# Routing for a mixture-of-experts block on one core: router weights stationary and 512 tokens moving, with the logits' quadrants copied by ScalarE and turned by VectorE

## The chip, the cores and the metric

The kernel runs on one core of one Trainium2 chip. The metric is device time in microseconds (us) of one execution. The profile shows one further execution, with TensorE (PE; its weight loads are PEld), VectorE (DVE), ScalarE (ACT), GpSimd (POOL) and the DMA queues.

## The reference

2048 tokens of 128 features pass a mixture of eight experts (top two of eight) with a shared expert, and then a sparse feed-forward block (top four of sixteen blocks). The result is added to the input.

```python
# first part, x: (2048, 128)
logits = (x @ wt.T + repeat(g @ wg.T)) / 2          # (2048, 8), g: one condition of 64 a sequence of 128
scores = softmax(logits); w, idx = top_k(scores, 2); w = w / sum(w)
y = sum_k w_k * (leaky(x @ w_gate[idx_k]) * (x @ w_up[idx_k])) @ w_down[idx_k]
y = y + (leaky(x @ sw_gate) * (x @ sw_up)) @ sw_down
...
# second part
prob = softmax(y @ w_router + b_router); mask = top_k(prob, 4) as 0/1 over 16 blocks
h = relu(y @ w1.T + b1)                              # 512 hidden, 16 blocks of 32
out = x + (h * mask) @ w2.T + b2
```

## The kernel before

Everything is kept feature by token: 128 features on the partitions, tokens along the free dimension, in four groups of 512 tokens (`g` or `f`, 0 to 3). A matmul of 128x128 weights against 512 tokens fills one PSUM bank. Each operand is split into a high and a low fp32r part, and a product is three matmuls (high times high, low times high, high times low), L880 to L882.

For a group the stages are: `gate(g, c)` and `up(g, c)` for c = 0 (shared expert) and 1 to 4 (expert pairs); `gates` (leaky relu, ScalarE) and `times_up` (VectorE, L578); `weight(g, c)`, a matmul that spreads the routing weights of the tokens over the rows of an expert pair; `times_weight` (VectorE, L586); `h_high` (ScalarE) and `h_low` (GpSimd, L234), the two parts of h; `down(g, c)`, which sums five products in `y_bank`; `y_high` (ScalarE) and `y_low` (VectorE, L590). Then for the second block `router2(g)`, `pick(g, 0..11)` on VectorE (softmax, top four, penalty), `exp2` and `pen_rows` on ScalarE, `ffn_up(f, c)`, `penalise(f, c)` (a matmul that adds minus a huge number where a block is not chosen), `relus`, `relu_low`, `ffn_down(f, c)` and `result(f)`.

The first routing is computed in two parts, group 0 alone and groups 1 to 3 together: `route_group` and `route_condition` on TensorE, `route(part, 0..20)` on VectorE with `exp1` on ScalarE, `turn_weights(g)` (VectorE transpose, L569) and `spread_weights(g)` (GpSimd, L249). `weight(g, 1)` waits for the last of these.

Nothing decides the order at run time. Each engine has its own program, a list of such calls written out by hand, and works it off in order; semaphores tie the engines together. An instruction that waits therefore holds all that stands behind it on its engine.

In both routers the 128 tokens of a tile are the stationary operand and the router's weights (16 or 32 columns with the high and low parts side by side, then 8 or 16) move. That gives logits with tokens on the partitions, as VectorE needs them. A further small matmul of ones adds the condition, or the bias.

Of the kernel before, what the change touches and what calls it, by code (L numbers as in the profile page):

```python
# [32 lines left out]
def build(nc: bass.Bass, x_t, w_in, w_down, w1_t, w2_t, small, select, out):  # L33
# [4 lines left out]
    with ctx:  # L38
# [3 lines left out]
        def sem(name):  # L42
# [10 lines left out]
        wt_sb, wr_sb, b2_sb = small_sb[:, WT:WR], small_sb[:, WR:B2], small_sb[:, B2:WG]  # L53
        wg_sb, cond_sb = small_sb[:, WG:COND], small_sb[:, COND:BR]
# [17 lines left out]
        b1_hi = sb("b1_hi", [128, HID], f32r)  # L72
# [11 lines left out]
        ones = sb("ones", [128, 128], f32r)  # L84
# [6 lines left out]
        l1, d1, e1, e1b, v1, v3, second, wun = (  # L91
            sb(n, [128, TILES, E]) for n in ("l1", "d1", "e1", "e1b", "v1", "v3", "second", "wun"))
# [16 lines left out]
        first, v2, wgt = (scratch(at_wide + i * TILES * E, TILES, E) for i in range(3))  # L109
# [103 lines left out]
        def _(pool):  # L213
# [1048 lines left out]
```

## Time and profile before

| | |
|---|---|
| median of 3 runs | 91.85 us (91.77 to 92.07) |
| the profiled execution | 92.07 us, of which the span of the profile is 90.3 |
| TensorE busy | 85.3 us, 94% of the span, 392 matmuls |
| VectorE | 64.3 us, 71% |
| ScalarE | 47.2 us, 52% |
| GpSimd | 43.1 us, 48% |
| granted TensorE clock | 1.00 |

Durations of matmuls overlap in the profile: a matmul's pace is read from the starts of two that follow each other, not from its duration. The busy shares are means over stages; what one stage waits for is read from its own rows.

### The profile page before, as it was taken

Reading aid. Unit: us, or ns where it says so; the run is one execution under the profiler, and the core shown is the slowest. Engines: PE = TensorE matmul, PEld = TensorE weight load, DVE = VectorE, ACT = ScalarE, POOL = GpSimd, SP = SyncE. Lnnn points to the kernel's source line nnn. Section 1 sums busy time; section 2 is a strip of 40 time slices with the busy share of each in tenths; the row PEclk is TensorE's granted clock in tenths of the full one; section 3 lists DMA queues with packets and bytes.
Section 4 is the critical chain, followed back from the end, with each engine's and each line's share of the span. In section 5 each row is a group of like instructions: output and inputs, shape, how many; then the busy total and the mean of one; then the engine's idle time right before and its main releaser. Section 6 shows DMA issues by size and latency. Waiting matters only on the chain.

```text
span 90.3 us, 1336 instructions
## 1 busy us (share of the span) xinstructions
PE 85.3 (94%) x392; PEld 68.5 (76%) x392; DVE 64.3 (71%) x207; ACT 47.2 (52%) x97; POOL 43.1 (48%) x48
## 2 busy tenths in 40 slices
PE   5999999799999999999999999999999999999950
PEld 4748979568878987888889888888788888887830
DVE  0048389998997788788764789674999538872970
ACT  0566396064788214489972560457674624337600
POOL 7319598439589954919997550005573000000000
PEclk9999999999999999999999999999999999999999
DMA  0899920000000000000000000000003003000024
GB/s 27 193 367 403 405 111 0 0 0 11 0 0 0 0 0 0 0 0 4 0 0 7 0 0 0 0 0 0 4 0 118 5 0 116 0 0 0 0 82 151
DMA packets 2742, 4.52 MB, mean 50 GB/s; under 512 B 432, under 2 KB 1328, under 8 KB 2736
## 3 DMA queue, kind: packets, MB, share of 16 engines
q1 hardware_dynamic: 2160, 4.00, 12.5%
q10 hardware_dynamic: 576, 0.45, 1.7%
q8 instruction: 3, 0.05, 0.3%
q14 instruction: 3, 0.02, 0.1%
HBM read 3.40 MB, written 1.05 MB: 49 GB/s over the span
## 4 chain that ended last, share of the span: by engine, by line
PE 78%; DMA 8%; DVE 5%; SPq 2%; ACT 2%; issue 1%; DVEq 0%
PE bank L880 13%; PE bank L882 12%; PE bank L881 12%; DMA x_raw<-x_t 8%; PE bank L984 5%; PE bank L978 5%; PE bank L979 5%; PE bank L968 4%; PE bank L1027 4%; PE bank L1040 4%; PE bank L1046 4%; PE bank L1041 4%; PE bank L891 2%; PE bank L886 2%; DVE den L535 1%; SPq L191 1%
## 5 line engine op out<-in xcount | busy, mean ns | idle before, releaser
L234 POOL TENSOR_TENSOR h_lo<-h,h_hi 128x512 fp32r<-128x512 f32 x19 | 24.4, 1298 | 14.7 <-ACT h_hi L343 14.6
L334 ACT ACTIVATE act_g<-bank 128x512 f32<-128x512 f32 x20 | 11.8, 594 | 8.8 <-PE bank L882 8.4
L880 PE MATMUL bank<-x_hi,win_hi 128*128 128x512 f32 x36 | 14.6, 407 | 0.5 <-DVE gu L578 0.5
L595 DVE SCALAR_TENSOR_TENSOR r_lo<-bank,r_hi 128x512 fp32r<-128x512 f32 x16 | 10.7, 681 | 5.0 <-ACT r_hi L371 5.0
L882 PE MATMUL bank<-x_lo,win_hi 128*128 128x512 f32 x36 | 14.1, 392 | 0.0
L881 PE MATMUL bank<-x_hi,win_lo 128*128 128x512 f32 x36 | 14.1, 391 | 0.0
L343 ACT ACTIVATE h_hi<-h 128x512 fp32r<-128x512 f32 x20 | 12.3, 626 | 2.8 <-DVE h L586 2.7
L586 DVE TENSOR_TENSOR h<-bank,gu 128x512 f32<-128x512 f32 x16 | 11.0, 687 | 3.0 <-PE bank L968 2.8
L371 ACT ACTIVATE r_hi<-bank 128x512 fp32r<-128x512 f32 x16 | 9.0, 597 | 7.3 <-PE bank L1027 7.1
L578 DVE TENSOR_TENSOR gu<-bank,act_g 128x512 f32<-128x512 f32 x16 | 10.8, 675 | 0.1
L880 PEld LDWEIGHTS bank<-x_hi,win_hi 128*128 128x128 f32 x36 | 6.8, 188 | 2.8 <-issue 1.2
L882 PEld LDWEIGHTS bank<-x_lo,win_hi 128*128 128x128 f32 x36 | 6.8, 188 | 1.6
L984 PE MATMUL bank<-h_lo,wdn_hi 128*128 128x512 f32 x20 | 7.9, 395 | 0.0
L978 PE MATMUL bank<-h_hi,wdn_hi 128*128 128x512 f32 x20 | 7.9, 394 | 0.0
L979 PE MATMUL bank<-h_hi,wdn_lo 128*128 128x512 f32 x20 | 7.9, 394 | 0.0
L881 PEld LDWEIGHTS bank<-x_hi,win_lo 128*128 128x128 f32 x36 | 6.8, 188 | 1.3
L968 PE MATMUL bank<-w_row,sel_w 128*128 128x512 f32 x16 | 6.5, 405 | 0.0
L880 PE MATMUL bank<-y_hi,w_hi 128*128 128x512 f32 x16 | 6.4, 400 | 0.0
L1040 PE MATMUL bank<-r_hi,w_hi 128*128 128x512 f32 x16 | 6.4, 398 | 0.0
L882 PE MATMUL bank<-y_lo,w_hi 128*128 128x512 f32 x16 | 6.3, 394 | 0.0
L881 PE MATMUL bank<-y_hi,w_lo 128*128 128x512 f32 x16 | 6.3, 394 | 0.0
L1041 PE MATMUL bank<-r_hi,w_lo 128*128 128x512 f32 x16 | 6.3, 393 | 0.0
(114 smaller groups left out, 160.0 us busy)
## 6 DMA issues: line engine op xcount, KB each, us to landing
x_raw<-x_t SPq DMA_DIRECT2D x4, 256.0 KB, 6.5
sel_sb<-select SPq DMA_DIRECT2D x1, 768.0 KB, 7.1
out<-x_raw SPq DMA_DIRECT2D x3, 256.0 KB, 2.0
w_raw<-w_t SPq DMA_DIRECT2D x2, 256.0 KB, 7.7
win_raw<-w_in ACTq DMA_DIRECT2D x3, 128.0 KB, 4.8
wdn_raw<-w_down SPq DMA_DIRECT2D x1, 320.0 KB, 7.5
win_raw<-w_in SPq DMA_DIRECT2D x2, 128.0 KB, 4.5
out<-x_raw SPq DMA_DIRECT2D x2, 128.0 KB, 1.9
```

The lines of the kernel that those rows point to most:

```text
L234: p.tensor_tensor(h_lo[g % 2][:, c, :], h[g % 2][:, c, :], h_hi[g % 2][:, c, :].bitcast(f32), ALU.subtract).then_inc(h_lo_ready, 1)
L334: a.activation(act_g[:, c, :], g_bank(g, c)[:, :], ACT.Prelu, alpha=LEAK).then_inc(gate_ready, 1)
L343: a.activation(h_hi[g % 2][:, c, :], h[g % 2][:, c, :], ACT.Copy).then_inc(h_hi_ready, 1)
L578: v.tensor_tensor(h[g % 2][:, c, :] if c == 0 else gu[g % 2][:, c - 1, :], u_bank(g, c)[:, :], act_g[:, c, :], ALU.mult).then_inc(gu_done, 1)
L586: v.tensor_tensor(h[g % 2][:, c, :], w_bank[:, :], gu[g % 2][:, c - 1, :], ALU.mult).then_inc(h_done, 1)
L595: v.scalar_tensor_tensor(r_lo[:, c, :], z_bank(f, c)[:, :], 0.0, r_hi[:, c, :].bitcast(f32), ALU.max, ALU.subtract).then_inc(r_lo_ready, 1)
L880: t_.matmul(dst, w_hi, m_hi, start=True, stop=False)
L881: t_.matmul(dst, w_lo, m_hi, start=False, stop=False)
L882: return t_.matmul(dst, w_hi, m_lo, start=False, stop=stop)
L978: t_.matmul(y_bank[:, :], wdn_hi[:, at], h_hi[g % 2][:, c, :], start=(c == 0), stop=False)
L979: t_.matmul(y_bank[:, :], wdn_lo[:, at], h_hi[g % 2][:, c, :], start=False, stop=False)
L984: last = t_.matmul(y_bank[:, :], wdn_hi[:, at], h_lo[g % 2][:, c, :], start=False, stop=(c == MC - 1))
```

## The change

Both routers now hold the router's weights still and let 512 tokens of a group move. The weights are repeated in the four quadrants of the columns (`wt_hl`, `wr_hl` are [128, 4, 32], each quadrant with the high and the low part), so that every quadrant of 32 output partitions holds the same logits of all 512 tokens. ScalarE copies from quadrant q the 32-token pieces q, q+4, ... of the tokens (`own_logits1(g)`, `own_logits2(g)`; four activations each, the second with the bias as a [32, 1] operand), and VectorE turns each 32x32 block (`turn_logits1(g)`, and the new first step of `pick(g, 0)`). After that tokens are on the partitions as before. The condition is one float32 matmul for all sixteen tiles into the scratch part of bank 7 (`give_condition`, tile `given`), and `route(part, 0)` adds it and the two parts of the logits in two additions instead of one reduction. `bias()`, `tile_logits_hi`, `tile_logits_lo` and `route_condition` are gone.

The turned logits take the memory of `w_turn` and `spare`, so `b1_high` waits for the routing's last weights. Some buffers of the routing are shared. `down(g, 0)` and the last `ffn_down_hi` now wait for `own2_ready` (ScalarE's copy) where they waited for the first step of `pick`. The written order of all four engines is new.

```diff
+            def own_logits1(g):
+                act.wait_ge(logit1_ready, g + 1)
+                logits = l1_bank(g).rearrange("p (t r) -> p t r", t=TG)
+                to = own1[:, g * TG * Q:(g + 1) * TG * Q].rearrange("p (t r) -> p t r", t=TG)
+                for q in range(QUADS):
+                    last = a.activation(to[quadrant(q), :, :], logits[quadrant(q), :, quadrant(q)], ACT.Copy)
+                last.then_inc(own1_ready, 1)
+
+            def own_logits2(g):
+                act.wait_ge(logit2_ready, g + 1)
+                if g > 1:
+                    act.wait_ge(tok2_ready, g - 1)
+                logits = y_bank.rearrange("p (t r) -> p t r", t=TG)
+                for q in range(QUADS):
+                    last = a.activation(own2[g % 2][quadrant(q), :, :], logits[quadrant(q), :, quadrant(q)], ACT.Identity,
+                                        bias=br_sb[quadrant(q), :])
+                last.then_inc(own2_ready, 1)
...
                 if n == 0:
-                    dve.wait_ge(logit1_ready, part + 1)
-                    v.reduce_sum(l1[:, ts, :], logits(L1_BANKS[part], 0, tiles, E).rearrange("p t s e -> p t e s"),
-                                 AX.X).then_inc(step1, 1)
+                    dve.wait_ge(tok1_ready, 1 if part == 0 else GROUPS)
+                    dve.wait_ge(given_ready, 1)
+                    v.tensor_tensor(v2[:, ts, :], given[:, ts, :], tok1[:, ts, 0:E], ALU.add).then_inc(step1, 1)
+                    after(1)
+                    v.tensor_tensor(l1[:, ts, :], v2[:, ts, :], tok1[:, ts, E:2 * E], ALU.add).then_inc(step1, 1)
...
+            def turn_logits1(g):
+                dve.wait_ge(own1_ready, g + 1)
+                v.transpose(tok1[:, g * TG:(g + 1) * TG, :].rearrange("p t e -> p (t e)"),
+                            own1[:, g * TG * Q:(g + 1) * TG * Q]).then_inc(tok1_ready, 1)
...
                 if n == 0:
-                    dve.wait_ge(logit2_ready, g + 1)
-                    v.reduce_sum(l2[:, :, :], logits(y_bank, 0, TG, NB).rearrange("p t s e -> p t e s"), AX.X)\
-                        .then_inc(step2, 1)
+                    dve.wait_ge(own2_ready, g + 1)
+                    v.transpose(tok2.rearrange("p t e -> p (t e)"), own2[g % 2].rearrange("p t r -> p (t r)"))\
+                        .then_inc(tok2_ready, 1)
+                    dve.wait_ge(tok2_ready, g + 1)
+                    v.reduce_sum(l2[:, :, :], tok2.rearrange("p t (s e) -> p t e s", s=2), AX.X).then_inc(step2, 1)
...
-            def route_group(part, g):
+            def route_group(g):
                 pe.wait_ge(x_hi_ready, g + 1)
...
+                if g > 1:
+                    pe.wait_ge(own1_ready, g - 1)
+                t_.matmul(l1_bank(g)[:, :], flat(wt_hl), group(x_hi, g), start=True, stop=False)
+                t_.matmul(l1_bank(g)[:, :], flat(wt_hl), group(x_lo, g), start=False, stop=True).then_inc(logit1_ready, 1)
+
+            def give_condition():
+                pe.wait_ge(ones_ready, 1)
+                pe.wait_ge(bdiag_ready, 1)
+                t_.matmul(given, ones[:, :], bdiag[:, :, :], start=True, stop=True).then_inc(given_ready, 1)
...
                 if c == 0 and g:
-                    pe.wait_ge(step2, STEPS2 * (g - 1) + 1)
+                    pe.wait_ge(own2_ready, g)
...
-                for t in range(TG):
-                    tile_logits_hi(y_bank, NB, t, t, y_hi[g % 2], wr_hl)
-                for t in range(TG):
-                    tile_logits_lo(y_bank, NB, t, t, y_lo[g % 2], wr_hl)
-                t_.matmul(logits(y_bank, 0, TG, NB)[:, :, 0, :], ones[:, :],
-                          br_hl[:, :].unsqueeze(1).to_broadcast([128, TG, NB]),
-                          start=False, stop=True, skip_group_check=True).then_inc(logit2_ready, 1)
+                t_.matmul(y_bank[:, :], flat(wr_hl), y_hi[g % 2][:, :], start=True, stop=False)
+                t_.matmul(y_bank[:, :], flat(wr_hl), y_lo[g % 2][:, :], start=False, stop=True).then_inc(logit2_ready, 1)
```

VectorE's list at the start of the routing of group 0, before (L492 is `route(0, 0)`, L578 `times_up`):

```order
L671 TENSOR_TENSOR wt_hl<-small_sb,wt_hl 128x8
L578 TENSOR_TENSOR h<-bank,act_g 128x512
L492 TENSOR_REDUCE l<-bank 128x32
L496 TENSOR_REDUCE bank<-l 128x4
L499 TENSOR_TENSOR d<-l,bank 128x32
L504 SCALAR_TENSOR_TENSOR v<-d,bank 128x32
L508 TENSOR_REDUCE bank<-v 128x4
L511 TENSOR_TENSOR bank<-v,bank 128x32
L515 TENSOR_REDUCE z<-e 128x4
```

And now (L605 is the turn of the logits, L527 and L529 the two additions, L619 `times_up`, bank2 that of `times_up(0, 1)`):

```order
L619 TENSOR_TENSOR h0<-bank1,act_g 128x512
L605 STREAM_TRANSPOSE spare<-w_turn 128x128
L527 TENSOR_TENSOR bank7<-bank7,spare 128x32
L529 TENSOR_TENSOR l1<-bank7,spare 128x32
L744 COPY bank7<-small_sb 128x8
L532 TENSOR_REDUCE bank7<-l1 128x4
L535 TENSOR_TENSOR d1<-l1,bank7 128x32
L540 SCALAR_TENSOR_TENSOR v1<-d1,bank7 128x32
L544 TENSOR_REDUCE bank7<-v1 128x4
L619 TENSOR_TENSOR gu0<-bank2,act_g 128x512
L547 TENSOR_TENSOR bank7<-v1,bank7 128x32
```

The routing begins with a turn and two additions, and `times_up(0, 1)`, which stood behind the whole routing of group 0, now stands inside it; `times_up(0, 2)` and `times_up(0, 3)` follow further on, still ahead of `turn_weights(0)`.

ScalarE's list in the same place, before (L315 `x_high`, L319 `win_high`, L334 `gates`, L328 `exp1(0)`):

```order
L319 ACTIVATE win_hi<-win_raw 128x256 x4
L334 ACTIVATE act_g<-bank 128x512
L315 ACTIVATE x_hi<-x_raw 128x512 x2
L319 ACTIVATE win_hi<-win_raw 128x256
L334 ACTIVATE act_g<-bank 128x512
L328 ACTIVATE e<-d 128x32
```

And now (L335 is `own_logits1(0)`, L319 `x_high`, L323 `win_high`, L356 `gates`, L350 `exp1(0)`):

```order
L323 ACTIVATE win_hi<-win_raw 128x256 x4
L356 ACTIVATE act_g<-bank 128x512
L335 ACTIVATE w_turn<-bank5 32x128 x4
L319 ACTIVATE x_hi<-x_raw 128x512
L356 ACTIVATE act_g<-bank 128x512
L323 ACTIVATE win_hi<-win_raw 128x256
L350 ACTIVATE e<-d 128x32
```

The four copies stand ahead of `x_high(1)`, and `x_high(2)` has moved behind `exp1(0)`.

TensorE's list at the end, before (L1027 `penalise`, L880 to L882 `ffn_up`, L1040 and L1041 the high part of `ffn_down`; pen_row1 belongs to group 3, bank2 is that of `ffn_up(3, 3)`):

```order
L1027 MATMUL bank4<-pen_row1,sel_p 128x512
L1027 MATMUL bank5<-pen_row1,sel_p 128x512
L1027 MATMUL bank1<-pen_row1,sel_p 128x512
L880 MATMUL bank2<-y_hi1,w1_hi 128x512
L881 MATMUL bank2<-y_hi1,w1_lo 128x512
L882 MATMUL bank2<-y_lo1,w1_hi 128x512
L1027 MATMUL bank2<-pen_row1,sel_p 128x512
L1040 MATMUL bank6<-r_hi,w2_hi 128x512
L1041 MATMUL bank6<-r_hi,w2_lo 128x512
```

And now (L1056 `penalise`, L1069 and L1070 the high part of `ffn_down`, L1075 the low part of `ffn_down(2, 3)`):

```order
L1075 MATMUL bank7<-r_lo,w2_hi 128x512
L1056 MATMUL bank4<-pen_row1,sel_p 128x512
L1056 MATMUL bank5<-pen_row1,sel_p 128x512
L1056 MATMUL bank1<-pen_row1,sel_p 128x512
L1056 MATMUL bank2<-pen_row1,sel_p 128x512
L1069 MATMUL bank6<-r_hi,w2_hi 128x512
L1070 MATMUL bank6<-r_hi,w2_lo 128x512
```

`ffn_up(3, 3)` has moved from between the last penalties to an earlier place. Between `router2(3)` and `penalise(3, 0)` stand now `ffn_up(2, 3)`, `ffn_down(1, 3)`, `ffn_up(3, 2)`, `penalise(2, 3)`, `ffn_up(3, 3)`, `ffn_down(2, 0)`, `ffn_up(3, 1)`, `ffn_down(2, 1)`, `ffn_down(2, 2)`, `ffn_up(3, 0)` and `ffn_down(2, 3)`: 31 matmuls.

## Rows read from the trace of the kernel before

**Rows 1.** The page: span, TensorE's busy time, the chain by engine.
```profile
span 90.3 us, 1336 instructions
...
PE 85.3 (94%) x392; PEld 68.5 (76%) x392; DVE 64.3 (71%) x207; ACT 47.2 (52%) x97; POOL 43.1 (48%) x48
...
PE 78%; DMA 8%; DVE 5%; SPq 2%; ACT 2%; issue 1%; DVEq 0%
```
**Rows 2.** Busy time by stretch: width, then each engine's time and instructions, clock.
```profile
16.60:32.20 15.60, 15.60 (x71) 12.27 (x72) 13.79 (x39) 8.74 (x16) 12.21 (x10) 1.00 0.01 2
```
**Rows 3.** Timeline of TensorE (start, duration, both us) around `router2(0)`.
```profile
30.48 0.51 PE L886 MATMUL bank<-wr_hl,y_hi 128*128 128x32 f32 x4
...
31.40 0.47 PE L880 MATMUL bank<-x_hi,win_hi 128*128 128x512 f32 x1
31.71 0.39 PE L881 MATMUL bank<-x_hi,win_lo 128*128 128x512 f32 x1
...
32.17 0.40 PE L880 MATMUL bank<-y_hi,w_hi 128*128 128x512 f32 x1
```
**Rows 4.** Timeline of TensorE around the first router and `weight(0, 1)`.
```profile
9.20 0.51 PE L886 MATMUL bank<-wt_hl,x_hi 128*128 128x16 f32 x4
...
11.12 0.48 PE L931 MATMUL bank<-x_lo,win_hi 128*128 128x512 f32 x1
11.44 0.40 PE L936 MATMUL bank<-x_hi,win_lo 128*128 128x512 f32 x1
...
13.95 0.51 PE L886 MATMUL bank<-wt_hl,x_hi 128*128 128x16 f32 x4
...
15.65 0.44 PE L912 MATMUL bank<-bdiag,ones 128*128 128x96 f32 x2
16.59 0.47 PE L880 MATMUL bank<-x_hi,win_hi 128*128 128x512 f32 x1 [0.51 <-DVE gu L578]
...
18.08 0.50 PE L968 MATMUL bank<-w_row,sel_w 128*128 128x512 f32 x1
```
**Rows 5.** Timeline of VectorE: router weights, routing of group 0, its turn, `y_low(0)`.
```profile
7.43 0.67 DVE L671 TENSOR_TENSOR wt_hl<-small_sb,wt_hl 128x8 fp32r<-128x8 f32 x1
...
10.43 0.22 DVE L492 TENSOR_REDUCE l<-bank 128x32 f32<-128x64 f32 x1 [1.68 <-PE bank L912]
...
13.15 1.22 DVE L535 TENSOR_SCALAR den<-den 128x4 f32<-128x4 f32 x1
...
16.58 0.31 DVE L569 STREAM_TRANSPOSE w_turn<-w_tok 128x128 f32<-128x128 f32 x1
...
29.22 0.69 DVE L590 TENSOR_TENSOR y_lo<-bank,y_hi 128x512 fp32r<-128x512 f32 x1 [0.56 <-ACT y_hi L349]
```
**Rows 6.** Timeline of GpSimd: `x_low(3)` and `spread_weights(0)`.
```profile
13.05 1.28 POOL L218 TENSOR_TENSOR x_lo<-x_raw,x_hi 128x512 fp32r<-128x512 f32 x1
...
16.97 1.06 POOL L249 TENSOR_TENSOR w_row<-w_turn,small_sb 128x512 fp32r<-128x512 f32 x1 [1.41 <-DVE w_turn L569]
```
**Rows 7.** Groups by line and shape: busy us, mean ns, idle before.
```profile
L363 ACT ACTIVATE pen_row<-pen_turn 32x128 fp32r<-32x128 f32 x16 | 4.9, 306 | 1.8 <-DVE pen_turn L658 1.7
```
**Rows 8.** Timeline of ScalarE: `x_high(1)`, `x_high(2)`, the last four relus.
```profile
7.85 0.62 ACT L315 ACTIVATE x_hi<-x_raw 128x512 fp32r<-128x512 f32 x1
10.39 0.63 ACT L315 ACTIVATE x_hi<-x_raw 128x512 fp32r<-128x512 f32 x1 [1.91 <-DMA x_raw<-x_t]
...
82.90 2.06 ACT L371 ACTIVATE r_hi<-bank 128x512 fp32r<-128x512 f32 x4 [0.59 <-PE bank L1027]
```
**Rows 9.** Timelines of VectorE and TensorE at the end.
```profile
77.28 0.21 DVE L625 TENSOR_REDUCE z<-e 128x4 f32<-128x64 f32 x1
...
79.79 0.31 DVE L658 STREAM_TRANSPOSE pen_turn<-pen_tok 128x128 f32<-128x128 f32 x1
...
82.47 0.86 PE L1027 MATMUL bank<-pen_row,sel_p 128*128 128x512 f32 x3
...
85.92 1.08 PE L1046 MATMUL bank<-r_lo,w_hi 128*128 128x512 f32 x4
```

More of the change, by code:

```diff
@@ L18 @@
 LEAK = 0.01
-WT, WR, B2, WG, COND, BR, BR_LAST, EYE, QUAD, IOTA, SMALL_COLS = (
-    sum((E, NB, 1, E, B, NB, NB, B, 4, E)[:i]) for i in range(11))
+WT, WR, B2, BR, WG, COND, EYE, QUAD, IOTA, SMALL_COLS = (
+    sum((E, NB, 1, 1, E, B, B, 4, E)[:i]) for i in range(10))
 Q = 32
@@ L464, in _ @@
             relus(2, 1)
+            relus(2, 2)
+            own_logits2(3)
             exp2(3)
-            relus(2, 2)
             relus(2, 3)
@@ L721, in _ @@
             route(0, 4)
+            times_up(0, 1)
             route(0, 5)
@@ L1119, in _ @@
             gate(2, 3)
-            down(1, 1)
+            down(1, 2)
             weight(1, 4)
-            down(1, 2)
+            gate(2, 4)
             up(2, 3)
             weight(2, 1)
-            gate(2, 4)
+            down(1, 3)
             up(2, 4)
+            weight(2, 2)
+            down(1, 4)
+            gate(3, 0)
+            up(3, 0)
+            weight(2, 3)
             penalise(0, 0)
-            weight(2, 2)
-            down(1, 3)
+            up(3, 1)
+            router2(1)
@@ L1130, in _ @@
+            gate(3, 1)
             penalise(0, 1)
-            gate(3, 0)
-            down(1, 4)
-            up(3, 0)
-            ffn_up(0, 2)
-            ffn_up(0, 3)
-            weight(2, 3)
-            router2(1)
-            penalise(0, 2)
-            gate(3, 1)
+            up(3, 2)
             weight(2, 4)
             down(2, 0)
+            ffn_up(0, 2)
+            penalise(0, 2)
+            down(2, 1)
+            weight(3, 1)
+            ffn_down(0, 0)
+            ffn_up(0, 3)
@@ L1156, in _ @@
+            gate(3, 3)
+            weight(3, 2)
+            ffn_down(0, 3)
+            ffn_up(1, 0)
+            down(3, 0)
+            penalise(1, 0)
+            down(3, 1)
+            weight(3, 3)
             ffn_up(1, 1)
-            router2(2)
-            ffn_down(0, 1)
-            penalise(1, 0)
             penalise(1, 1)
-            weight(3, 3)
-            ffn_down(0, 2)
             up(3, 4)
-            ffn_down(0, 3)
             gate(3, 4)
-            down(3, 0)
+            ffn_up(1, 2)
@@ L1167, in _ @@
+            ffn_down(1, 0)
+            weight(3, 4)
             ffn_up(1, 3)
-            ffn_up(1, 2)
             penalise(1, 2)
```

409 lines of the change are left out of this document (197 added, 212 removed).

## Prediction

> **What bounds the kernel now.** I read the page first: TensorE is busy 85.3 of 90.3 us and the chain that ended last is 78% TensorE [rows 1]. Then the timeline of TensorE alone: from 16.59 us on one matmul starts as soon as its place in the stream comes, until the last four at 85.92 [rows 4, 9]. The pace is read from there. After the first second router comes the row at 32.17 [rows 3], and the row of the last four begins at 85.92 [rows 9]. Between them stand 219 matmuls of 512 columns and three more second routers. With 1.00 us for each router (below) that leaves (85.92 - 32.17 - 3.00) / 219 = 0.232 us a matmul. So whatever leaves TensorE's stream shortens the kernel, unless a wait grows in its place. VectorE is the engine nearest to that: between 16.6 and 32.2 us it works 13.79 of 15.60 us [rows 2].
>
> The profiled execution took 92.07 us and the three runs have a median of 91.85. I sum against 92.07 and take 0.22 off at the end.
>
> **What TensorE loses and gains.** A second router is four tiles by 16 or 32 columns twice, and a bias matmul. It starts at 30.48 and the next full matmul at 31.40; that one's successor comes 0.31 later, 0.08 above the pace [rows 3]: 1.00 us for nine small matmuls, 0.11 each, although they stream almost nothing. Now it is two matmuls of 512 columns, 0.46. Four of them: 4 x 0.54 = 2.1 us less.
>
> The first router takes 9.20 to 11.12 plus 0.09 (groups 0 and 1, with the first condition matmul), and 13.95 to about 16.0 (groups 2 and 3, the second condition matmul at 15.65 and its end) [rows 4]: 4.0 us. Now it is eight matmuls of 512 columns, 1.86, and one plain float32 product of 128 columns for the condition. Its nearest row is the 96-column one, 0.44 for its two halves [rows 4]; I take 0.30. So 4.0 - 2.2 = 1.8 us less. Besides, TensorE waits 0.51 us before 16.59 for `times_up(0, 1)`, behind the routing on VectorE [rows 4]. Without any new wait the gain would be 2.1 + 1.8 + 0.5 = 4.4 us.
>
> **The start, stage by stage.** The new stream puts waits in other places.
> - `router1_high` now stands ahead of `x0_low`, `router1_low` ahead of `condition`. I take 0.25 us for the first and up to 0.67 for the second, the duration of L671 today [rows 5]. `route_group(0)` then starts at about 7.5 us.
> - From there TensorE has 0.46 (route), 1.62 (seven `first` matmuls), 0.30 (condition) and 15 matmuls up to `up(0, 3)`: 13.4. With `route_group(1)`, `up(0, 4)`, `gate(1, 0)`, `route_group(2)`, `up(1, 0)` and `gate(1, 1)` it reaches `weight(0, 1)` at 17.2.
> - ScalarE copies group 0's four quadrants. No row shows such a copy from PSUM; the nearest is the same shape for the penalty's rows, 0.306 us each, 1.25 for four with their issue [rows 7]. Below it cannot be much less than that (a copy is an activation of 128 elements either way), above I bound it by four whole-bank relus, 2.06 [rows 8]. I take 1.25, by the row of its own size: 8.1 to 9.35. `x_high(1)` queues behind it, at 7.85 today; the third piece of x comes only at 10.39 [rows 8], so ScalarE has caught up by then.
> - VectorE turns them (0.31, as L569 [rows 5]), and the routing starts at 9.65 instead of 10.43 [rows 5]. Two additions replace one reduction, +0.25. The row L535 is where the trace holds a surprise: a tensor_scalar of four elements takes 1.22 us, from 13.15 to the end of GpSimd's `x_low(3)`, 13.05 + 1.28 [rows 5, 6]. Now it comes at about 13.25, with `times_up(0, 2)` ahead of it, and three `times_up` lie inside the routing before its weights are turned. Adding the pieces at their rows' lengths ends `turn_weights(0)` at 15.95 if that instruction slips in between two of GpSimd's, 16.95 if it is held again. Then 1.06 us of `spread_weights(0)` [rows 6]: `weight(0, 1)` can start at 17.05 to 18.05, TensorE is there at 17.2. I take 17.7 (18.08 today, with nine fewer full matmuls done [rows 4]).
> - From `weight(0, 1)` to `router2(0)` lie 46 matmuls and `route_group(3)`: 48 x 0.232 = 11.1, so 28.8. VectorE goes today from the end of the turn (16.89) to the end of `y_low(0)` (29.91) in 13.0 us [rows 5]. Now one `times_up` less, no `bias` and two routing steps later (-1.6), three turns and an addition more (+1.05): about 12.5, so 28.95 from 16.45. Both engines arrive together, VectorE 0.15 later. The four in-order queues will not mesh this well, so I add 0.3: `router2(0)` and `up(2, 0)` are done at 29.7, where today they are done at 32.17 [rows 3]. Gain so far **2.5 us**; bounds 29.1 and 30.6.
>
> The Trainium skill (SBUF — State Buffer, Who interferes with whom) says that VectorE and GpSimd share a port pair as an exclusive lock, and that the second to issue waits for the whole instruction. The 1.22 us of L535 agree with it. By the rule the added turns and the additions that read PSUM go free; were the other small VectorE steps held as L535 is, the start would end near the upper bound.
>
> **The middle.** Three more second routers save 3 x 0.54 = 1.6 us. TensorE is not free to wait: `down(g + 1, 0)` now waits until ScalarE has copied the logits out of `y_bank` (`own2_ready`), where it waited for one VectorE reduction. Behind `router2(1)` eight matmuls, 1.86 us, cover 0.2 + 1.25; behind `router2(2)` thirteen, 3.0 us. What waits behind the copy on ScalarE is `h_high(2, 1)`, needed by a `down` 10 matmuls later. VectorE gets a 0.31 turn more a group; between `y_low(0)` and `y_low(1)` I count 13.2 us of work for it against 14.6 of TensorE. That is tighter than today, so I charge **0.5 us** of new waits in the middle (between 0 and 1.5).
>
> **The tail.** Let T be the end of `router2(3)` in the stream. ScalarE is in `relus(2, 2)` until T + 0.23, copies until T + 1.5; turn and reduction until T + 2.1, maximum, difference, exponential; `result(1)` (0.67) then holds VectorE until T + 3.17. From the sum over e2 to the end of the turn it is 77.28 to 80.10 today, 2.82 [rows 9]: T + 6.0, four row copies 1.25: T + 7.3. TensorE has 31 matmuls for that, 7.2 us: `penalise(3, 0)` starts 0.15 late. Then all four penalties stand together, and `ffn_up(3, 3)`, which today parts them, is gone: the relu starts 0.43 after the first penalty (82.47 to 82.90 [rows 8, 9]), so the output's first matmul at +1.05 where the stream is ready at +0.93, and the low parts end as late as the stream. Tail together **0.35 us**.
>
> The Trainium skill (ScalarE: Activation LUTs, What ACT_TABLE_LOAD costs) states about 93 ns more for a [128,1] pointer operand, which `own_logits2` has as its bias. By it each block of four costs up to 0.37 us more; on the tail's chain that would be an estimated 0.3 us later, in the middle it is hidden. No row here shows such an operand on ScalarE.
>
> **The sum.** -2.5 - 1.6 + 0.5 + 0.35 = -3.25; 92.07 - 3.25 = 88.8, less 0.22: **88.6 us**.
>
> **Rivals.**
> 1. *The start or the middle takes back more*: `weight(0, 1)` at 18.05 and `router2(0)` behind a late `y_low(0)`, up to 0.9 more (30.6), and 1.5 instead of 0.5 in the middle. 88% of VectorE's time is taken between 16.6 and 32.2 [rows 2], which speaks for it; against it, the routing starts 0.8 earlier. Time 89.5 to 91.3, middle 90.2. Chance 0.22.
> 2. *Everything meshes*: no start loss beyond the bound 29.1, none in the middle, tail as summed: -3.1 - 1.6 + 0.35 = -4.35, 87.5. Chance 0.08.
> 3. *The pointer bias slows `own_logits2`*: were one such copy about 0.40, between the 0.306 row and a whole relu's pitch of 0.5, T + 7.3 becomes T + 7.6, and 88.9. The page cited above gives this. I hold it at 0.3; it stays inside my forecast's band.
> 4. *Slower*: a quadrant copy out of PSUM is dear. ScalarE is in order, and each block of four stands ahead of `x_high(1)`, of `gates` and of `exp`. Tail and first block are unhidden: each us that a block costs above 1.25 is lost about three times (start, `down(2, 0)`, tail). The gain of 3.25 is gone at 1.1 more a block, 0.58 a copy, which is a whole 128x512 relu's length. At 0.8 a copy: 3.2 a block, 3 x 1.95 = 5.9 lost, 94.5. Against it: a relu out of PSUM over four times the elements has a pitch of 2.06 / 4 = 0.52 [rows 8]. Chance 0.07.
> 5. *No change*: rival 1 with 1.1 a term on top, both ends at once; 0.04.
>
> **How the numbers follow.** Forecast (rival 3 inside it), 87.8 to 89.5: 0.59. The range goes down to the meshing case, since its cost is only chance, and up over most of rival 1: 87.5 to 90.6, holding about 0.8. What a measurement of this kernel tells from no change is about 0.3%, 0.3 us. Faster 0.59 + 0.22 + 0.08 - 0.04 (rival 1's far end) = 0.85, same 0.05, slower 0.10.
>
> **What would show it.** TensorE's stream: two 512-column matmuls at each router, next start 0.23 later with no 0.31 step. `weight(0, 1)` between 17.0 and 18.1. `up(2, 0)` and `router2(0)` done by 29.1 to 30.6. Idle time of TensorE between there and `penalise(3, 0)` of at most 1 us, and 31 matmuls between `router2(3)` and it with a gap under 0.5. Quadrant copies near 0.31 us. The prediction is wrong if a copy takes over 0.5, if TensorE waits on `own2_ready` or `y_lo` for over 1 us, or if the routing's weights come later than at 18.1.

## The result and the profile after

The changed kernel takes 90.42 us (median of 4 runs, 90.34 to 90.45), the kernel before 91.96 beside it; the ratio is 0.9838, interval 0.9816 to 0.986. It is 1.6% faster: the direction is as forecast and the time lies in my range, but 3.3 us were forecast and 1.5 came. In the profiled executions it is 92.07 against 90.44. (Some executions of the kernels, on some chips most of those of before, lie about 1.3 us higher at a granted clock of 0.98; so I compare the experiments by their medians with the 90.3 to 90.4 of the changed kernel and the 91.96 of before, not with the executions of before beside them.)

The page, to be read beside [rows 1]: span and instructions, busy times, the chain that ended last.

```profile
span 88.4 us, 1277 instructions
...
PE 81.9 (93%) x338; PEld 62.9 (71%) x338; DVE 68.5 (77%) x215; ACT 57.1 (65%) x129; POOL 43.3 (49%) x49
...
PE 71%; DVE 10%; ACT 7%; DMA 5%; issue 3%; ACTq 0%; DVEq 0%
```

TensorE is busy 3.4 us less (the working had 3.9 off its stream), but the span fell by 1.9, and the chain now passes 17% of the span through VectorE and ScalarE where it passed 7%. Where that happens, the busy time by stretch shows (width, then TensorE's busy time; it overlaps within a stretch, so only the idle part counts). Of before, around the same places in the stream:

```profile
32.17:74.30 42.13, 42.13 (x193) 34.44 (x191) 31.31 (x103) 23.80 (x50) 20.38 (x17) 1.00 0.02 7
74.30:86.40 12.10, 12.10 (x59) 9.96 (x58) 9.30 (x33) 5.71 (x13) 0.00 (x0) 1.00 0.06 22
```

And of after:

```profile
30.22:72.38 42.16, 41.81 (x181) 33.24 (x180) 36.19 (x111) 29.61 (x65) 22.27 (x18) 1.00 0.02 7
72.38:84.50 12.12, 11.32 (x49) 8.51 (x48) 9.32 (x33) 6.19 (x15) 0.00 (x0) 1.00 0.12 45
```

Before, TensorE never idles in either; now it does in both. TensorE's timeline (start, duration) names the places: the first router, `weight(0, 1)`, `router2(0)`, `router2(2)`, `ffn_down(2, 0)` and the end.

```profile
7.44 0.50 PE L971 MATMUL bank<-x_hi,win_lo 128*128 128x512 f32 x1 [0.37 <-DVE win_lo L732]
8.12 0.47 PE L943 MATMUL bank<-x_hi,wt_hl 128*128 128x512 f32 x1 [0.19 <-issue]
...
18.23 0.40 PE L1003 MATMUL bank<-w_row,sel_w 128*128 128x512 f32 x1
...
28.95 0.40 PE L932 MATMUL bank<-x_lo,win_hi 128*128 128x512 f32 x1
29.68 0.47 PE L1028 MATMUL bank<-y_hi,wr_hl 128*128 128x512 f32 x1 [0.32 <-issue]
...
30.22 0.40 PE L930 MATMUL bank<-y_hi,w_hi 128*128 128x512 f32 x1
...
55.07 0.39 PE L932 MATMUL bank<-x_lo,win_hi 128*128 128x512 f32 x1
55.81 0.47 PE L1028 MATMUL bank<-y_hi,wr_hl 128*128 128x512 f32 x1 [0.35 <-DVE y_lo L631]
...
75.56 0.39 PE L932 MATMUL bank<-y_lo,w_hi 128*128 128x512 f32 x1
76.64 0.50 PE L1069 MATMUL bank<-r_hi,w_hi 128*128 128x512 f32 x1 [0.70 <-DVE x_raw L641]
...
80.87 1.08 PE L1056 MATMUL bank<-pen_row,sel_p 128*128 128x512 f32 x4
...
82.04 0.47 PE L1069 MATMUL bank<-r_hi,w_hi 128*128 128x512 f32 x1
...
83.99 1.09 PE L1075 MATMUL bank<-r_lo,w_hi 128*128 128x512 f32 x4
```

What is lost at a row is its start less the start of the row before it, less the pace of 0.228: 0.73 - 0.23 = 0.50 us before `router2(0)`, for instance, 0.51 before `router2(2)` and 0.85 before `ffn_down(2, 0)`. The row 30.22 answers to 32.17 of [rows 3]: 1.95 us gained at the start. From there to the last four matmuls (83.99) it is 53.77 us, before 53.75 [rows 3, 9]. **All of the gain is made in the first 30 us; what three shorter routers save behind it is taken back.**

The routers cost what was forecast: 29.68 to 30.22 is two matmuls and a restart. The copies, grouped by line and shape (busy us, mean ns), to be read beside [rows 7]:

```profile
L344 ACT ACTIVATE own<-bank,small_sb 32x128 f32<-32x128 f32 x16 | 5.8, 360 | 3.2 <-PE bank L1029 3.0
...
L385 ACT ACTIVATE pen_row<-pen_turn 32x128 fp32r<-32x128 f32 x16 | 4.9, 307 | 3.6 <-DVE pen_turn L701 3.4
L335 ACT ACTIVATE w_turn<-bank 32x128 f32<-32x128 f32 x16 | 4.3, 267 | 0.6 <-PE bank L944 0.3
```

The plain copy out of PSUM (267 ns) is cheaper than the row I went by (306), the one with a bias pointer (360) is dearer.

In three places a VectorE step is long and ends when a product of GpSimd ends. VectorE's timeline, start, middle and the tail's `result(1)`:

```profile
6.43 0.95 DVE L732 TENSOR_TENSOR win_lo<-win_raw,win_hi 128x256 fp32r<-128x256 f32 x1
7.31 0.71 DVE L714 TENSOR_TENSOR wt_hl<-small_sb,wt_hl 128x32 fp32r<-128x32 f32 x1
...
26.41 0.99 DVE L571 TENSOR_SCALAR den<-den 128x12 f32<-128x12 f32 x1
...
28.89 0.68 DVE L631 TENSOR_TENSOR y_lo<-bank,y_hi 128x512 fp32r<-128x512 f32 x1
...
50.48 0.69 DVE L619 TENSOR_TENSOR gu<-bank,act_g 128x512 f32<-128x512 f32 x1 [0.87 <-ACT act_g L356]
...
51.54 1.24 DVE L674 TENSOR_TENSOR s<-e,rz 128x64 f32<-128x64 f32 x1
52.70 0.68 DVE L636 SCALAR_TENSOR_TENSOR r_lo<-bank,r_hi 128x512 fp32r<-128x512 f32 x1
53.30 0.73 DVE L679 SCALAR_TENSOR_TENSOR cand<-s 128x64 f32<-128x64 f32 x1
...
54.98 0.68 DVE L631 TENSOR_TENSOR y_lo<-bank,y_hi 128x512 fp32r<-128x512 f32 x1
...
75.85 0.74 DVE L641 SCALAR_TENSOR_TENSOR x_raw<-bank,small_sb,x_raw 128x512 f32<-128x512 f32 x1
```

GpSimd's:

```profile
6.16 2.50 POOL L226 TENSOR_TENSOR win_lo<-win_raw,win_hi 128x256 fp32r<-128x256 f32 x3 [3.01 <-ACT win_hi L323]
...
16.31 1.06 POOL L253 TENSOR_TENSOR w_row<-w_turn,small_sb 128x512 fp32r<-128x512 f32 x1 [1.10 <-DVE w_turn L610]
...
22.24 5.13 POOL L237 TENSOR_TENSOR h_lo<-h,h_hi 128x512 fp32r<-128x512 f32 x4 [0.82 <-ACT h_hi L365]
...
47.63 6.31 POOL L237 TENSOR_TENSOR h_lo<-h,h_hi 128x512 fp32r<-128x512 f32 x5 [1.60 <-ACT h_hi L365]
```

A step of 64 elements a partition (51.54) takes 1.24 us; in the tail, with GpSimd done, the same line takes 0.22. I call such a step held. `cand` (53.30) is held too, 0.73 us for 0.22, and `y_low(2)` stands behind both. Ahead of them ScalarE's copies with the pointer had made VectorE late. My reading was that these together are the wait at 55.81; two experiments below test it.

### The profile page after: what moved, and what is told of

Same layout as the page of the kernel before. It is cut to its first block, busy times and chain, and to the rows that moved or that the text cites. A ratio compares the mean times of both kernels' runs of the same rounds, so it can differ in the third digit from the quotient of the medians.

```text
span 88.4 us, 1277 instructions
## 1 busy us (share of the span) xinstructions
PE 81.9 (93%) x338; PEld 62.9 (71%) x338; DVE 68.5 (77%) x215; ACT 57.1 (65%) x129; POOL 43.3 (49%) x49
## 4 chain that ended last, share of the span: by engine, by line
PE 71%; DVE 10%; ACT 7%; DMA 5%; issue 3%; ACTq 0%; DVEq 0%
PE bank L930 12%; PE bank L932 11%; PE bank L931 11%; DMA small_sb<-small 5%; PE bank L1069 4%; PE bank L1014 4%; PE bank L1019 4%; PE bank L1013 4%; PE bank L1003 4%; PE bank L1075 3%; PE bank L1070 3%; ACT own L344 3%; PE bank L1056 3%; ACT h_hi L365 2%; DVE s L674 1%
## 5 line engine op out<-in xcount | busy, mean ns | idle before, releaser
L356 ACT ACTIVATE act_g<-bank 128x512 f32<-128x512 f32 x20 | 11.7, 593 | 3.8 <-PE bank L932 2.6
L619 DVE TENSOR_TENSOR gu<-bank,act_g 128x512 f32<-128x512 f32 x16 | 10.7, 673 | 1.1 <-ACT act_g L356 1.1
L344 ACT ACTIVATE own<-bank,small_sb 32x128 f32<-32x128 f32 x16 | 5.8, 360 | 3.2 <-PE bank L1029 3.0
L385 ACT ACTIVATE pen_row<-pen_turn 32x128 fp32r<-32x128 f32 x16 | 4.9, 307 | 3.6 <-DVE pen_turn L701 3.4
L1069 PE MATMUL bank<-r_hi,w_hi 128*128 128x512 f32 x16 | 6.4, 403 | 0.8 <-DVE x_raw L641 0.7
L253 POOL TENSOR_TENSOR w_row<-w_turn,small_sb 128x512 fp32r<-128x512 f32 x4 | 4.2, 1062 | 4.5 <-DVE w_turn L610 4.5
L1070 PE MATMUL bank<-r_hi,w_lo 128*128 128x512 f32 x16 | 6.3, 391 | 0.0
```

The lines of the kernel that those rows point to most:

```text
L356: a.activation(act_g[:, c, :], g_bank(g, c)[:, :], ACT.Prelu, alpha=LEAK).then_inc(gate_ready, 1)
L619: v.tensor_tensor(h[g % 2][:, c, :] if c == 0 else gu[g % 2][:, c - 1, :], u_bank(g, c)[:, :], act_g[:, c, :], ALU.mult).then_inc(gu_done, 1)
```

## The experiments

Each time is the median of six executions unless another number is given. Every expectation names its own two theories; the letters hold within it. In short my theory was that the missing gain sits in a handful of waits, each with one late instruction ahead of it that could stand elsewhere or be shorter; the rivals were that a longer chain binds, so that a wait taken away only comes back behind it, or that the new forms or the new order as such cost it.

**The two halves of the change.** `new_forms_old_order` is the changed kernel with the order lists of before (the new steps put in where their operands are ready); `old_forms_new_order` is the kernel before with the new order lists.

> The changed kernel's matmuls, copies and turns with the four lists in the order of before, the copies put in where their logits come and the turns ahead of the first routing steps. Theory A (3.9 us of TensorE are saved and the copies' delay needs the new order to be covered): 91 to 92.5, the gain is lost in waits. Theory B (the order hardly matters): within 0.4 us of 90.4.

> The kernel before (tokens stationary, 73 small router matmuls with their conditions and bias, no quadrant copies, no turns of logits) with all four engines' lists in the order of the changed kernel. Theory A (the gain comes from TensorE's shorter stream, the order is only fitted to it): about as long as before, 91.5 to 92.5. Theory B (the new order is a good part of the gain): under 91.2.

Measured: 100.28 us (99.75 to 102.38) and 93.84 (92.66 to 95.91). Both are above the ranges of both theories, the first by 8 us, the second by 1.3. Neither half is worth anything alone. The new order with the old forms keeps every small matmul and adds waits of its own (0.71 us on `r_lo` before `ffn_up` at 54.03). The new forms save TensorE's time only if something covers their latency; in the old order the four longest waits of TensorE are (in total, times, longest):

```profile
PE bank L1056 <- ACT pen_row L385: 2.2, 1, 2.2
PE bank L930 <- ACT act_g L356: 2.0, 1, 2.0
PE bank L930 <- DVE gu L619: 1.5, 1, 1.5
PE bank L943 <- issue: 1.3, 1, 1.3
```

And near the start such waits cost more than themselves. Stretches of TensorE in the same run (width, busy, granted clock):

```profile
14.00:18.10 4.10, 2.25 (x6) 0.68 0.00 0
18.10:22.00 3.90, 3.90 (x11) 0.50 0.00 0
22.00:30.00 8.00, 8.00 (x35) 0.98 0.00 1
```

TensorE idles 2.0 us before 14.59 and 1.3 before 17.57. From 18.10 to 22.00 the granted clock is at 0.50, the lower of its two levels (1.2 GHz), and the matmuls follow each other at 0.43 us instead of 0.23. The first long one (0.63 us, not 0.40) is at 15.69, so the clock had fallen after the first wait alone.

**The pointer.** `no_bias_pointer` leaves the second routers' bias out, so that the four copies are plain.

```diff
-  last = a.activation(own2[..], logits[..], ACT.Identity, bias=br_sb[quadrant(q), :])
+  last = a.activation(own2[..], logits[..], ACT.Copy)
```

> The changed kernel with own_logits2 as a plain Copy instead of Identity with the bias as a [32,1] operand (the second router's bias is left out). Theory A (a pointer operand costs time on ScalarE): four copies take 1.11 us, as own_logits1's do, instead of 1.48, the tail's chain ends about 0.37 us earlier, and the kernel takes 90.0 to 90.2. Theory B (the 360 ns come from what else is in flight, not from the operand): four copies stay at 1.4 to 1.5 and the time at 90.4.

Measured 89.43 us (88.95 to 91.03), 1.0 below the changed kernel and 0.6 below the range of theory A. ScalarE's timeline of this run, and below it of the changed kernel (four copies a row):

```profile
44.60 1.11 ACT L344 ACTIVATE own<-bank 32x128 f32<-32x128 f32 x4 [0.56 <-PE bank L1028]
55.34 1.11 ACT L344 ACTIVATE own<-bank 32x128 f32<-32x128 f32 x4 [0.32 <-PE bank L1028]
```

```profile
45.42 1.48 ACT L344 ACTIVATE own<-bank,small_sb 32x128 f32<-32x128 f32 x4 [0.56 <-PE bank L1029]
56.55 1.48 ACT L344 ACTIVATE own<-bank,small_sb 32x128 f32<-32x128 f32 x4 [0.61 <-PE bank L1029]
```

1.48 - 1.11 = 0.37 us for four, 93 ns each: the figure that the Trainium skill states for a [128,1] pointer operand (ScalarE: Activation LUTs, What ACT_TABLE_LOAD costs), and the trace agrees, here with a [32,1] one. (The edit also put Copy in place of Identity; no run separates the two.) The size was right; I had it on one chain, the tail's, and it stands on those to `y_low(2)` and `result(1)` too. The wait before `ffn_down(2, 0)` fell from 0.85 us to 0.34. About 0.5 us of its profiled execution (88.95) is something else: there `win0_low` happened not to be held (0.42 us), and `route_group(0)` started at 7.59 instead of 8.12.

**Is TensorE's stream still the bound?** `two_more_matmuls` adds two matmuls by zeros to each second router, 8 x 0.229 = 1.83 us.

```diff
+                for _ in range(2):
+                    t_.matmul(y_bank[:, :], warm[:, :], y_hi[g % 2][:, :], start=False, stop=False)
```

> The changed kernel with two more 512-column matmuls (by zeros) in each second router, eight in all, 1.83 us of TensorE. Theory A (TensorE's stream bounds all of the middle): slower by 1.8 us, 92.2. Theory B (in the middle VectorE and ScalarE bound, and TensorE has slack): the three in the middle are partly hidden, the waits before router2(0) and router2(2) stay, and the kernel is slower by 1.0 us or less.

Measured 92.06 us (12 runs): +1.65. Nine tenths of the added TensorE work is paid, as theory A had it. But the zeros stand ahead of each router's last matmul, so they also delay the copies and picks behind it. The run shows that time put in there is paid; it does not tell TensorE's stream from the chain behind the routers.

**The tail.** Three edits at the wait of `ffn_down(2, 0)`. It writes `o_bank`, which `result(1)` must have read first, and `result(1)` stands on VectorE behind four steps of group 3's `pick`.

```diff
 swap_ffn_down20 (TensorE)       router2_3_early (TensorE; own_logits2(3),
                                 relu_low(2, 2) moved to match, and
                                 ffn_up(3, 1) ahead of ffn_down(2, 0) too)
-            ffn_down(2, 0)      +            router2(3)
             ffn_up(3, 1)                     penalise(2, 2)
+            ffn_down(2, 0)                   ffn_down(1, 2)
                                 -            router2(3)

 result2_own_bank
-            return y_bank if f == GROUPS - 1 else o_bank
+            return y_bank if f == GROUPS - 1 else w_bank if f == 2 else o_bank
             (result(1) then stands behind the last pick)
```

> The changed kernel with ffn_up(3, 1) ahead of ffn_down(2, 0) on TensorE, so that result(1) is done when ffn_down(2, 0) comes. Theory A (the chain from router2(3) over ScalarE's copies and pick(3) to penalise(3, 0) is the bound of the tail): the idle time before ffn_down(2, 0), 0.85 us, is gone, but about 0.8 us of waiting stands before penalise(3, 0), and the time stays within 0.2 us of 90.4. Theory B (the wait for result(1) is itself what costs): 89.6.

> The changed kernel with router2(3) four matmuls earlier on TensorE (ahead of penalise(2, 2) and ffn_down(1, 2)), own_logits2(3) ahead of relus(2, 2) on ScalarE, relu_low(2, 2) behind pick(3, 2) on VectorE, and ffn_up(3, 1) ahead of ffn_down(2, 0). Theory A (the tail's chain from router2(3) is the bound): penalise(3, 0) starts about 0.8 us earlier without TensorE idling before it, 89.6. Theory B (the bound is elsewhere in the tail, TensorE's work or the outputs): 90.2 or more.

> The changed kernel with ffn_down(2) summed in bank 3 (free after the last routing weight) instead of bank 7, so that it doesn't wait for result(1), and result(1) behind pick(3, 11) on VectorE. Theory A (the tail's bound is the chain from router2(3) over the copies and pick(3), in which result(1) is 0.66 us, beside TensorE's stream that waits 0.85 us for result(1)): no idle time before ffn_down(2, 0), penalise(3, 0) 0.7 to 0.85 us earlier, 89.6 to 89.8. Theory B (something else holds the end): 90.2 to 90.4.

Measured 90.3 (89.83 to 90.38), 90.17 (89.94 to 91.83) and 90.01 us (89.92 to 90.3). Each takes the wait on `result(1)` away or shortens it, and each gets at most 0.4 of 0.85 us back (0.1, 0.3 and 0.4, of which the 0.1 is no more than the changed kernel's own 90.29 to 90.42). The next thing is late by over half as much: `pen_row` before `penalise(3, 0)` in the first and third (0.49 us), `r_lo` before `ffn_up(3, 3)` in the second (0.54). The 89.6 to 89.8 that I expected of the last two came in neither. Here the rival was right as to single edits: there are two chains, `result(1)` and `router2(3)` to `penalise(3, 0)`, and both have to be made shorter.

**The start and the middle.** `x0_low_first` puts `router1_high` behind `x0_low` and `win0_low`. `y_low_first` puts `y_low(0)` ahead of `route(1, 15)` and `y_low(2)` ahead of `times_weight(3, 1)`; `y_low_and_relu_first` also puts `relu_low(0, 3)` ahead of `pick(1, 10)`.

```diff
 x0_low_first            y_low_first                y_low_and_relu_first, in addition
-   router1_high()      +   y_low(0)               +   relu_low(0, 3)
    x0_low()                route(1, 15) .. (1, 17)     pick(1, 10)
    win0_low()          -   y_low(0)                    pick(1, 11)
+   router1_high()      +   y_low(2)               -   relu_low(0, 3)
                            times_weight(3, 1)
                        -   y_low(2)
```

> The changed kernel with router1_high behind x0_low and win0_low on VectorE, as before. Theory A (router1_high pushed win0_low behind the start of GpSimd's win_low(1), which held it: 0.95 us instead of 0.42): win0_low at 0.42 us, TensorE's start 0.5 us earlier up to weight(0, 1), and 0.3 to 0.5 us of it left at the end, 89.9 to 90.1. Theory B (VectorE's later routing steps set router2(0) anyway): the start is earlier but router2(0) is not, and the time stays at 90.3 to 90.4.

> Two steps of VectorE are brought forward: y_low(0) stands ahead of route(1,15) to route(1,17), y_low(2) ahead of times_weight(3,1). Theory A (the middle lost its gain in waits on y_low that I priced at 0.5 us and that came to 0.96): the extra waits of router2(0) at 29.68 (0.50 us) and of router2(2) at 55.81 (0.51 us) shrink by 0.3 us each or more, what stands behind them loses little, and the time is 89.6 to 89.9 us. Theory B (the waits on y_low only make visible that some other chain, such as the gates' r_low and the groups behind it, is as late): the waits come back within 2 us of the same places before ffn_up, and the time stays at 90.2 to 90.5 us.

> As y_low_first, where the gain was lost to a wait of 0.68 us on relu_low(0,3) at 58.46: it stood behind pick(1,10), whose pen_tok took 1.30 us, just as long as GpSimd's h_low of 56.14 to 57.43. Here relu_low(0,3) goes ahead of pick(1,10) too. Theory A (the lost time stood behind single VectorE steps held by GpSimd, and is had back by what stands ahead of them): no wait over 0.2 us between 30 and 60 us, and 89.7 to 89.9 us. Theory B (each move only hands the wait on, to penalise(1,0) or a group behind it): 90.2 to 90.4 us.

`x0_low_first`: 90.33 us. `win0_low` took 0.42 as theory A had it, but `router1_high` was held in its place (0.72 us instead of 0.18), and `route_group(0)` started at 8.06, which neither theory had. `y_low_first`: 90.41 us, nothing, as theory B had it. Both waits on `y_lo` went, and one on `r_lo` came. TensorE in that run:

```profile
58.46 0.50 PE L1075 MATMUL bank<-r_lo,w_hi 128*128 128x512 f32 x1 [0.68 <-DVE r_lo L636]
```

with VectorE and GpSimd just ahead of it:

```profile
56.14 1.29 POOL L237 TENSOR_TENSOR h_lo<-h,h_hi 128x512 fp32r<-128x512 f32 x1 [2.45 <-ACT h_hi L365]
```

```profile
56.18 1.30 DVE L697 TENSOR_SCALAR pen_tok<-rest 128x64 f32<-128x64 f32 x1
...
57.75 0.65 DVE L636 SCALAR_TENSOR_TENSOR r_lo<-bank,r_hi 128x512 fp32r<-128x512 f32 x1
```

`pen_tok`, which takes 0.20 us in the tail, began 0.04 after one of GpSimd's products and ended 0.05 after it, and `relu_low(0, 3)` stood behind it. With that moved ahead (`y_low_and_relu_first`): 89.82 us (89.76 to 89.9), and no such wait.

**GpSimd itself.** Two runs leave VectorE's order as it is. `short_h_low` cuts GpSimd's `h_low` of groups 2 and 3 to 16 of 512 columns, which leaves most of the third term of their down projection out. `gpsimd_starts_later` changes one line:

```diff
             clear()
+            pool.wait_ge(rt_lo_ready, 1)
             win_low(1)
```

> The changed kernel, with GpSimd's h_low of groups 2 and 3 cut to 16 of 512 columns: most of the third term of the last two groups' down projection is left out, semaphores and order stand. Theory A (the middle's waits come from VectorE's steps with two operands in SBUF, which run as long as GpSimd works: s 1.24 us, d 0.68, pen_tok 0.92 beside 0.1 to 0.2 us elsewhere): these steps fall to 0.3 us or less, y_lo before router2(2) is done 0.5 us or more earlier, its wait (0.51 us) all but goes, and the time is 89.7 to 90.0 us. Theory B (the chain through ScalarE's four copies of 1.48 us and act_g sets y_lo, whatever GpSimd does): the steps may be short, but the wait stays above 0.3 us and the time at 90.2 to 90.4 us.

> The changed kernel, where GpSimd's first win_low waits for router1_low, so that nothing of GpSimd runs beside win0_low and router1_low. Theory A (GpSimd's work holds them: 0.95 and 0.71 us beside 0.42 and about 0.2): win0_low takes about 0.45 us and router1_low 0.2 to 0.3, route_group(0) starts at 7.3 to 7.5 us instead of 8.12, router2(0) moves by as much if win_lo and x_lo from GpSimd are still in time, and the time is 89.8 to 90.1 us. Theory B (these steps take their time for another reason, or the later win_lo and x_lo, 0.9 us behind, make TensorE wait instead): route_group(0) at 7.9 us or later, or a new wait of 0.5 us before 18 us, and the time is 90.2 us or more.

`short_h_low`: 89.8 us. VectorE's rows, to be read beside 51.54, 53.30 and 54.98 above:

```profile
51.54 0.23 DVE L675 TENSOR_TENSOR s<-e,rz 128x64 f32<-128x64 f32 x1
...
52.28 0.22 DVE L680 SCALAR_TENSOR_TENSOR cand<-s 128x64 f32<-128x64 f32 x1
...
54.09 0.69 DVE L632 TENSOR_TENSOR y_lo<-bank,y_hi 128x512 fp32r<-128x512 f32 x1 [0.56 <-ACT y_hi L372]
```

`s` starts at the same time and takes 0.23 instead of 1.24; `y_lo` is done 0.9 us earlier, and TensorE reaches `router2(2)` without a wait. `gpsimd_starts_later`: 89.66 us (89.52 to 89.81). VectorE, then TensorE:

```profile
6.46 0.42 DVE L733 TENSOR_TENSOR win_lo<-win_raw,win_hi 128x256 fp32r<-128x256 f32 x1
...
6.79 0.18 DVE L715 TENSOR_TENSOR wt_hl<-small_sb,wt_hl 128x32 fp32r<-128x32 f32 x1
```

```profile
7.26 0.39 PE L944 MATMUL bank<-x_hi,wt_hl 128*128 128x512 f32 x1
```

Both steps are short, the first router starts 0.86 us earlier, and `router2(0)` 0.9 (28.77 against 29.68). GpSimd's first products start 0.9 us later, and nothing waits for them. These two runs show that GpSimd's work is what makes these steps long, at the start and before `router2(2)`. They leave the wait before `router2(0)` as it was (0.47 us in both).

**Together.** `after_again` is the changed kernel once more. `all_waits_covered` has the edits of `y_low_first`, `x0_low_first`, `router2_3_early` and `result2_own_bank`, with `ffn_up(3, 1)`, `ffn_down(2, 0)`, `ffn_up(3, 3)` in this order. `covered_bias_on_vector` adds the bias on VectorE:

```diff
-  v.reduce_sum(l2[:, :, :], tok2.rearrange("p t (s e) -> p t e s", s=2), AX.X)
+  v.tensor_tensor(s2[:, :, :], tok2[:, :, 0:NB], small_sb[:, BROW:]..., ALU.add)
+  v.tensor_tensor(l2[:, :, :], s2[:, :, :], tok2[:, :, NB:], ALU.add)
```

`best_of_all` is that with the line of `gpsimd_starts_later` in place of `x0_low_first`, and `relu_low(0, 3)` ahead of `pick(1, 10)`.

> The changed kernel once more, as the base of the other runs of this set on the same chip. Both theories: 90.3 to 90.5 us, 0.98 of the kernel before. A base above 90.8 would mean that the differences of this set are to be read against it and not against 90.42.

> All the reorderings together: y_low(0) and y_low(2) brought forward, router1_high behind x0_low, router2(3) with its quadrants' copies one ffn_up earlier, ffn_down(2,0) ahead of ffn_up(3,3), in a bank of its own, so that it doesn't wait for result(1), which itself moves behind the last pick. Theory A (each wait that I left out of the sum is one of order, about 0.3 us each and nearly additive): 88.5 to 89.2 us, with the waits before router2(0), router2(2) and ffn_down(2,0) at 0.1 to 0.2 us each. Theory B (behind the waits stands one chain of VectorE and ScalarE in the tail, 7 us and more from the end of router2(3), so that they only hand over to each other): 89.8 to 90.1 us, as the three single changes of order that gave 0.1 to 0.4 us, with a wait of 0.6 us or more before penalise(3,0).

> As all_waits_covered, and the second routers' bias is no longer added by ScalarE through a pointer: the quadrants are copied plainly, and VectorE adds the bias and the second half in two additions in place of the reduction. Theory A (the pointer costs 0.37 us per group of four copies on the chains to y_low and to the result, and 0.9 us over the kernel when nothing takes its place; one more addition of 0.1 to 0.2 us per group takes a part of it back): 88.0 to 88.7 us and 0.2 to 0.7 us below all_waits_covered. Theory B (the 0.9 us of the kernel without the bias came from the shorter chain as a whole, and an addition more on VectorE takes it all back): within 0.15 us of all_waits_covered.

> As covered_bias_on_vector (89.23 us), with GpSimd's first win_low behind router1_low in place of the moved router1_high, and relu_low(0,3) ahead of pick(1,10). Theory A (the waits of 0.87 us before route_group(0) and of 0.49 us before ffn_up(0,3) are each a held VectorE step): 88.1 to 88.5 us, with at most 0.4 us of them left. Theory B (they hand over to GpSimd's later products and to the picks): 88.9 to 89.3 us.

Measured 90.29, 89.4, 89.23 and **87.93 us** (87.86 to 88.22); the last is 0.956 of the 91.96 us of before, and below the 88.1 to 88.5 of theory A. `all_waits_covered` fell short of its 88.5 to 89.2, for it still had the held step of the start and 0.72 us on `r_lo` at 58.23. Beside it, taking the pointer away and giving VectorE one more addition a group was worth only 0.17 us, less than theory A's 0.2 to 0.7. That a shorter copy buys little once the order covers its chain is my reading; no run has the covered order without the added addition. In the last kernel the list of TensorE's waits holds one entry, before its first matmul:

```profile
PE bank L1091 <- DVE warm L708: 1.1, 1, 1.1
```

It beats both kernels: 2.5 us below the changed one.

## Why the prediction was right or wrong

The forecast sum against the profiled executions:

| term | forecast | measured |
|---|---|---|
| start, to the matmul after `router2(0)` | -2.5 | -1.95 |
| three second routers | -1.6 | -1.6 |
| new waits in the middle | +0.5 | +0.96 |
| tail | +0.35 | +1.3 |
| pace of the other matmuls | 0 | about -0.6 |
| outside the span (92.07 - 90.3; 90.44 - 88.4) | 0 | +0.27 |
| sum | -3.25 | -1.6 |

- **TensorE's saving** was right: busy 3.4 us less and two matmuls a router.
- **Start.** The bounds for the end of `router2(0)` held (30.22 in 29.1 to 30.6), the value was 0.5 short. The step that failed: "`route_group(0)` then starts at about 7.5 us". It started at 8.12, behind `win0_low` and `router1_low`, both held by GpSimd. I had allowed for the second and had not asked it of the first; the one-line wait of `gpsimd_starts_later` gave 7.26. I had cited the rule on the shared port (SBUF — State Buffer, Who interferes with whom, in the Trainium skill) and then charged the hold at one instruction, `den` of group 0, which was not held this time (0.19 us at 13.79). By the rule every VectorE step with two inputs in SBUF is open to it while GpSimd reads SBUF, and a cast or a tensor_scalar can be. The runs agree: `win0_low`, `router1_low`, `s` and `cand` are of the first kind, `router1_high`, `den` and `pen_tok` of the second, while a reduction (0.21 us at 48.09) and a turn (0.31 at 41.34) beside GpSimd were not longer. The routing's weights were there at 17.37 (16.31 + 1.06), inside my 17.05 to 18.05. It was TensorE that came late to `weight(0, 1)`, at 18.23 for my 17.2: 0.62 us by the late start, 0.24 before the matmul at 17.46, the rest in small restarts.
- **Before `router2(0)`** TensorE waited 0.50 us, about what I had put there (0.15 + 0.3), but I had named no cause for most of it. `y_low(0)` stood behind three routing steps, with `y_hi` there since 27.93, and ahead of these `den` (26.41) was held, 0.99 us for 0.2, until a product of GpSimd ended at 27.37. Order alone covers it (`y_low_first` has no such wait); by the rows, 0.8 us less of `den` would have done so too, and no run takes only this hold away.
- **Middle.** 0.5 was charged for 0.96 us, inside its bounds of 0 to 1.5. The working compared VectorE's sum of 13.2 us with TensorE's 14.6 and found room. More than half of the 0.96 is the wait before `router2(2)` (0.51). It comes from two held steps (`s` 1.01 us longer, `cand` 0.5) on a VectorE that the copies had made late: with GpSimd's work cut it is gone, without the pointer it is 0.21.
- **Tail.** This is the term that was most mis-sized and the main step that failed, 0.35 for 1.3: "`penalise(3, 0)` starts 0.15 late" behind 31 matmuls that take 7.2 us. I laid one chain, `router2(3)` to `penalise(3, 0)`, against 31 matmuls. I left out that one of those 31 waits itself: `ffn_down(2, 0)` for `result(1)` (0.85 us). My own working had `result(1)` done at T + 3.17, and TensorE comes there at T + 2.95 (75.79, T being 72.84); it was done at T + 3.75 (75.85 + 0.74). The output's first matmul came 0.26 us behind the four penalties (82.04 against 80.87 + 0.91), for the 0.12 of the working, and the rest of the 1.3 is in slower first matmuls behind these waits. The chain too was longer than T + 7.3: the last relu ran its full 0.60 (0.2), the copies 1.48 for 1.25 (0.2), in all T + 7.8; the wait on `result(1)` covered that, and it showed when the bank was changed.
- **Rivals.** Rival 1 is what happened, in its time (89.5 to 91.3) and in that start and middle took back more; it had 0.22. That the time fell into its range is partly luck, for the tail, which did most, was in none. Rival 3's price was right (93 ns a copy), its reach was not. A copy never took over 0.37 us, so rival 4 fell. Of the signs of being wrong that I had set, one was met, and just: TensorE waiting on `y_lo` for over 1 us (0.50 + 0.51). The routing's weights were in time (17.37). `weight(0, 1)` at 18.23 lies outside my 17.0 to 18.1, and the gap among the 31 matmuls (0.85) is above the 0.5 that I had allowed.
- **Left open.** The pace: full matmuls follow each other at 0.231 to 0.232 us on average in both kernels with the old forms, at 0.228 to 0.229 in those with the new ones, whatever the order. The same holds for the 0.27 us outside the span, which again comes with the new forms (2.0 against 1.8) and not with the order. I did not look for the cause of either.

## What to carry to other kernels

When TensorE is shortened, list for every matmul that then comes earlier what it waits for, bank reuse included, and not only for the ones the change touches: the tail's loss was a `result` of another group. Lay VectorE's steps against TensorE in their written order, since a sum of work says nothing on what stands in front of the one step that is waited for. And mark each small VectorE step that has two inputs in SBUF, or is a cast or tensor_scalar there, while GpSimd works: put the urgent step ahead of it, or let GpSimd start after it; here one line on GpSimd (0.6 to 0.8 us) and three calls moved on VectorE (0.5 to 0.6 us), run singly, gave in sum 1.1 to 1.4 us, nearly the 1.5 of the whole change.

## What the hardware showed that I had not expected

- A VectorE step of 64 elements a partition took 1.24 and 1.30 us beside GpSimd, 0.2 us without; a cast of 32 elements was held as well (0.72 us instead of 0.18), while steps with one input in PSUM were not longer (`r_lo` 0.68 either way).
- An idle stretch of TensorE of 2.0 us (before 14.59) and one of 1.3 us (before 17.57) were followed by 3.9 us at a granted clock of 0.50.
- A bias pointer costs 93 ns on a copy of 32x128, a third of the 277 ns that the copy takes without it (1.11 us for four).
